# A vision block with routed experts: half 1's routing queued before the first expert slots, and constant matmuls in TensorE's waits

**Profiler page.** How to read it: one execution, slowest core, us unless ns; L and a number is a source line. 1 busy time by engine, 2 the same in 40 slices (tenths; PEclk the granted TensorE clock), 3 DMA queues, 4 the chain that set the end, 5 groups by cost and what they waited for, 6 DMA issues and landing times.

```text
span 144.0 us, 2845 instructions
## 1 busy us (share of the span) xinstructions
PE 100.8 (70%) x970; PEld 92.3 (64%) x970; DVE 78.4 (54%) x269; ACT 65.4 (45%) x197; POOL 59.6 (41%) x73
## 2 busy tenths in 40 slices
PE   0699974945794003079999999968899999996000
PEld 0689944634683001078899999967599999995000
DVE  0003889659558777703897677910754454840032
ACT  2100036348416013925687767563167667774000
POOL 8901130000000087830000077887787877777500
PEclk9999999995599555556999999999999999999755
DMA  4999999999100011137000011139111034101163
GB/s 111 345 371 359 244 172 155 321 370 358 51 0 5 0 37 56 37 84 212 9 0 0 0 42 37 58 81 269 57 59 55 36 109 132 55 36 59 55 179 113
DMA packets 18413, 17.01 MB, mean 118 GB/s; under 512 B 3168, under 2 KB 14592, under 8 KB 18400
## 3 DMA queue, kind: packets, MB, share of 16 engines
q1 hardware_dynamic: 16352, 13.60, 34.9%
q0 software_dynamic: 1472, 3.03, 5.9%
q10 hardware_dynamic: 576, 0.21, 0.6%
HBM read 11.28 MB, written 5.55 MB: 117 GB/s over the span
## 4 chain that ended last, share of the span: by engine, by line
POOL 22%; PE 22%; issue 18%; DVE 16%; DMA 11%; ACT 6%; SPq 2%; POOLq 1%; DVEq 0%; ACTq 0%
POOL pair_y L340 18%; PE bank L357 7%; PE bank L410 5%; POOL sorted_x L321 4%; DMA x_sb<-in_x_t 4%; ACT hid L658 2%; PE bank L492 2%; DMA x_sb<-sorted_x 2%; DMA sorted_x<-n_sb,dest 2%; DMA v_sb<-pair_y 2%; PE bank L364 2%; PE bank L419 2%; DMA pair_y<-v_sb,ids 2%; DVE spread L789 1%; PE bank L390 1%
## 5 line engine op out<-in xcount | busy, mean ns | idle before, releaser
L658 ACT ACTIVATE hid<-bank,wbuf 128x128 f32<-128x128 f32 x120 | 34.2, 369 | 21.7 <-PE bank L492 21.7
L321 POOL DMA_INDIRECT sorted_x<-n_sb,dest x16 | 16.9, 1055 | 55.2 <-DVE dest L854 30.2
L340 POOL DMA_INDIRECT pair_y<-v_sb,ids x30 | 31.4, 1047 | 9.0 <-issue 7.2
L502 PE MATMUL bank<-wbuf,hid 128*128 128x128 f32 x240 | 31.9, 276 | 0.7 <-ACT hid L658 0.7
L492 PE MATMUL bank<-slots_t,wbuf 128*128 128x128 f32 x240 | 31.9, 277 | 0.6 <-DVE slots_t L891 0.6
L492 PEld LDWEIGHTS bank<-slots_t,wbuf 128*128 128x128 f32 x240 | 29.1, 192 | 1.8 <-DVE slots_t L891 1.8
L502 PEld LDWEIGHTS bank<-wbuf,hid 128*128 128x128 f32 x240 | 29.2, 192 | 1.1 <-ACT hid L658 1.1
L886 DVE COPY wbuf<-experts 128x1028 f32 x30 | 21.3, 717 | 12.4 <-PE bank L502 9.0
L357 PE MATMUL bank<-wtok_sb,x_sb 128*128 128x128 f32 x96 | 12.9, 300 | 5.3 <-DMA x_sb<-in_x_t 5.3
L357 PEld LDWEIGHTS bank<-wtok_sb,x_sb 128*128 128x128 f32 x96 | 12.4, 214 | 5.6 <-DMA x_sb<-in_x_t 5.6
L410 PE MATMUL bank<-spread,v_two 128*32 128x128 f32 x128 | 7.3, 421 | 7.5 <-issue 5.8
(11 more groups left out here) (126 smaller groups left out, 118.3 us busy)
## 6 DMA issues: line engine op xcount, KB each, us to landing
experts<-in_w SPq DMA_DIRECT2D x16, 256.0 KB, 5.7
x_sb<-in_x_t SPq DMA_DIRECT2D x7, 384.0 KB, 7.3
sorted_x<-zeros SPq DMA_DIRECT2D x2, 975.0 KB, 16.5
x_sb<-sorted_x SPq DMA_DIRECT2D x2, 780.0 KB, 5.0
v_sb<-pair_y SPq DMA_DIRECT2D x8, 128.0 KB, 2.5
out_tokens<-hbo_sb SPq DMA_DIRECT2D x8, 64.0 KB, 1.7
pair_y<-v_sb,ids POOLq DMA_INDIRECT x30
x_sb<-sorted_x SPq DMA_DIRECT2D x2, 195.0 KB, 2.6
```

The costliest lines, as they stand in the source:

```text
L321: pool.indirect_dma_start(out=sorted_x[half], out_offset=bass.IndirectOffsetOnAxis(ap=dest[:, half, k, j:j + 1], axis=0), in_=n_sb[:, half ...
L340: pool.indirect_dma_start(out=pair_y[half], out_offset=bass.IndirectOffsetOnAxis(ap=ids[:, half, t:t + 1], axis=0), in_=y_sb[:, half, t], ...
L502: last = nc.tensor.matmul(bank[OUT_BANKS[n % 2]][:, 0:D], hid[:, n % 2, c], wbuf[:, n % RING, W2_AT + c * D:W2_AT + (c + 1) * D], start=(c ...
L658: nc.scalar.activation(hid[:, par, c], bank[HID_BANKS[par]][:, c * P:(c + 1) * P], ACT.Gelu, bias=wbuf[:, buf * ROUND + b, B1_AT + c:B1_AT ...
```

**Starting point.**

- median of three runs: 147.25 us
- profiled execution: its time / its span: 145.77 / 144.0 us
- busy: TensorE / VectorE / ScalarE / GpSimd: 70% / 54% / 45% / 41%
- `weighted(0)`, L410 x64: from 35.24, 3.69 us
- VectorE's five masks of half 0, L789: 2.08 us
- one mask on ScalarE, L619 (mean): 0.71 us
- six weight fetches, L886: from 55.91, 4.42 us
- first `up` of the tiles, L492: 67.85 us
- half 1's scatter on GpSimd, L321: from 83.19 us
- one `pair_y` write on GpSimd, L340 (mean): 1.05 us, with 0.30 us between two
- last TensorE matmul ends: 132.38 us

**Task.**

```python
h = patches(x) @ W.T + b                       # 1024 x 768 by 768 x 128
h = h + attention(layernorm(h))                # 8 heads of 16; each image attends to its own 16 tokens
y = layernorm(h)
hn = layernorm(y) * ln_g + ln_b
logits = hn @ w_r.T + b_r                      # 8 experts
top2, idx = top_k(logits, 2); gates = softmax(top2)
hid = gelu(hn @ W1[e] + b1[e])                 # 128 -> 512, exact gelu
out = h + y + sum(gates * (hid @ W2[e] + b2[e]))
```

**Modification.** Half 1's `project`, `router_rows` and `router` are put ahead of `slots(0)` on TensorE, its `rank` after `up(1)`; VectorE's and ScalarE's programs follow that order. Half 1's softmax weights are spread by VectorE and ScalarE (5 and 3 masks; before, 8 on ScalarE). Its normalised rows are made by GpSimd in place of ScalarE, and the first transposed slots are copied by ScalarE in place of VectorE. Matmuls of a constant bfloat16 tile of ones into an unused bank are queued on TensorE in its waits. The changes of waits on semaphores are left out below.

```diff
-P_SHARE = (5, 0)
+P_SHARE = (5, 5)
...
+            def rows_normalised():                     # GpSimd
+                pool.wait_ge(s_roots, 2)
+                for j in range(HG):
+                    g = HG + j
+                    last = nc.gpsimd.tensor_scalar(n_sb[:, g, 0:D], h_sb[:, g], mv[:, j, 0:1], rstd[:, 1, j:j + 1],
+                                                   ALU.subtract, ALU.mult)
+                last.then_inc(s_norm2, 1)
+
             scatter(0)
             base(0)
+            rows_normalised()
             scatter(1)
             base(1)
...
                         if g == 0 and c % (KC // 2) == 0:   # TensorE, patches
+                            if c:
+                                keep_running(7, 2)
                             pe.wait_ge(s_wtok[2 * c // KC], 16)
...
+                    if g == 0:
+                        keep_running(7, 2)
+
+            def keep_running(to, count):
+                for _ in range(count):
+                    nc.tensor.matmul(bank[to][:].rearrange("p (g t) -> p g t", t=P), ones[:],
+                                     ones[:].unsqueeze(1).to_broadcast([P, HG, P]), start=True, stop=True)
...
+            pe.wait_ge(s_pool, 3)
+            keep_running(7, 9)
             patches(0)
...
             centre_router()
+            keep_running(0, 6)
             pe.wait_ge(s_p, 1)
             transposes(bank[3], weights_of(0), s_pT)
             project_v(1)
+            keep_running(1, 7)
             weighted(0)
...
             rank(0)
+            pe.wait_ge(s_vp, 2)
+            keep_running(0, 28)
             pe.wait_ge(s_p, 2)
             transposes(bank[4], weights_of(1), s_pT)
+            keep_running(0, 10)
             weighted(1)
+            project(1)
+            pe.wait_ge(s_ptc, 2)
+            keep_running(4, 5)
+            router_rows(1)
+            keep_running(4, 2)
+            router(1)
             slots(0)
-            project(1)
             up(0)
             for n in range(1, HALVES * TILES):
...
                 up(n)
+                if n == 1:
+                    rank(1)
                 down(n - 1)
-                if n == ROUND - 1:
-                    router_rows(1)
-                if n == ROUND:
-                    router(1)
-                if n == 2 * ROUND - 1:
-                    rank(1)
...
             attended(1)                                # ScalarE
+            to_router(1)
+            slots_transposed(0, 0)
             expert_round(0, 0, first=True)
-            to_router(1)
-            rows_normalised(1)
             expert_round(1, 1)
...
             place(0)                                   # VectorE
-            once_normalised(0)
             below_maximum(1)
             over_sum(1)
+            once_normalised(0)
+            spread_weights(1)
...
             for n in range(RING):
                 fetch(n, n, first=True)
-            dve.wait_ge(s_cols, 16)
-            transposed(0, 0)
             residual(1)
             twice_rooted(1)
+            choose(1)
+            place(1)
+            dve.wait_ge(s_cols, 16)
             transposed(1, 1)
             pair_ids(0)
             once_normalised(1)
             for b in range(ROUND):
                 fetch(RING + b, b)
-            choose(1)
             transposed(2, 0)
-            place(1)
```

More of the change, by code:

```diff
@@ L629, in to_router, with rows_normalised, slots_transposed @@
                 nc.scalar.activation(hh_t[:, half], bank[1 + half][:], ACT.Identity).then_inc(s_hht, 1)
[L631 to L637, removed]
+            def rows_normalised():
+                act.wait_ge(s_roots, 1)
+                for g in range(HG):
+                    last = nc.scalar.activation(n_sb[:, g, 0:D], h_sb[:, g], ACT.Identity, scale=rstd[:, 1, g:g + 1],
+                                                bias=shift[:, g:g + 1])
                 last.then_inc(s_norm2, 1)
+            def slots_transposed(r, buf):
+                act.wait_ge(s_st, r + 1)
+                nc.scalar.activation(slots_t[:, buf], bank[SLOT_BANKS[buf]][:, 0:ROUND * P], ACT.Identity,
+                                     scale=cols_sb[:, 2:3], bias=cols_sb[:, 3:4]).then_inc(s_slt, 1)
             def gate_tanh(half):
@@ L677, in _ @@
             to_router(0)
-            rows_normalised(0)
+            rows_normalised()
             exponentials(1)
@@ L808, in twice_rooted @@
                 inverse_root(var[:], work[:], rstd[:])
-                nc.vector.scalar_tensor_tensor(shift[:], mv[:, :, 0], -1.0, rstd[:, 1], ALU.mult,
-                                               ALU.mult).then_inc(s_roots, 1)
+                if half == 1:
+                    dve.sem_inc(s_roots, 1)
+                if half == 0:
+                    nc.vector.scalar_tensor_tensor(shift[:], mv[:, :, 0], -1.0, rstd[:, 1], ALU.mult,
+                                                   ALU.mult).then_inc(s_roots, 1)
             def once_normalised(half):
@@ L970, in _ @@
                 fetch(RING + b, b)
-            choose(1)
             transposed(2, 0)
-            place(1)
             dve.wait_ge(s_texp, 2)
-            fetch(RING + ROUND, ROUND)
+            for b in range(ROUND):
+                fetch(RING + ROUND + b, ROUND + b)
             transposed(3, 1)
-            for b in range(1, ROUND):
-                fetch(RING + ROUND + b, ROUND + b)
             for b in range(ROUND):
```

**Estimate beforehand.** One chain through TensorE, VectorE and ScalarE bounds the kernel up to the first expert tile, then TensorE paces the 30 tiles. Gains of 2.5 + 1.7 + 1.3, plus up to 1 from routing, taken as 6.2, gave 141.0 us, range 138.0 to 144.5.

**Outcome.** The edit saved 3.7% of the run time.

The changed kernel takes 140.07 us (median of four runs, 139.70 to 140.21) against 146.55 us for the kernel before beside it: a ratio of 0.963 (95% interval 0.959 to 0.967). The medians lie 6.5 us apart, by the ratio it is some 5.4 us, and the profiled executions (140.21 and 145.77 us) have spans of 138.4 and 144.0 us, 5.6 apart.

A forecast was written before the change was run, and what follows sets the result against it.

The forecast's parts named there:

- The sum, 6.2 us: Whole kernel: 2.5 at the first `down`, 1.7 of slots' wait, 1.3 at the end, up to 1 more from routing.
- The clock: TensorE's weighted sums of both halves: if constant matmuls hold the clock, each gets about 1.65 us shorter.
- The masks: Half 1's softmax weights: five masks on VectorE beside three on ScalarE end about 3 us sooner than eight on ScalarE.
- I keep about 2.5 at the first `down`: Before the tiles: of some 7 us won by the end of weighted(1), waits for half 1's routing leave about 2.5.
- The way to no gain, constant matmuls that overrun: Ahead of half 1's weights: at 0.49 us each, 28 constant matmuls take 13.7 in a 6.6 gap; time near 148.
- The loop and the end: Expert tiles: the 1.7 us slots' wait goes, about 0.9 of routing leaves; at the end GpSimd's 1.3 us lateness goes.

**Why the prediction was right, and which of its steps were not.**

The forecast was 141.0 us in a range of 138.0 to 144.5, faster; measured were 140.07 us against 146.55 (ratio 0.963, interval 0.959 to 0.967). The sum, 6.2 us, lies between the 5.4 that the ratio gives and the 6.5 between the medians, but two of its terms were off, one too large by 2.1 us and one too small by 1.1, so that the total came so near is in part luck.

**The main cause is the earlier routing of half 1, in room that masks and clock had made.** From the first `down` to the end of the last it is 58.7 us in place of 62.4, and the span ends 10.1 us after that in place of 11.6: together 5.2 of the 5.6 us by which the spans of the profiled executions differ. Every trace with the new order showed this (58.7 to 59.2, and 10.1 to 10.3), none with the old order did (62.4 to 62.7, and 11.6 to 11.7). Masks and constant matmuls alone, with the old order, gave a ratio of 0.995 (0.987 to 1.004). With one of the parts beside it taken away, the new order gave less: 143.28 us (ratio to before 0.984) with the eight masks on ScalarE, and 143.64 (0.976) without the constant matmuls in half 1's waits. Without any constant matmul it was 140.95 us once and 145.2 or more three times, so what all of them are worth is open. The order without masks and constants, and the moves of half 1's normalised rows to GpSimd and of the first slots' copy to ScalarE, were not run by themselves. The order costs some 5 us ahead of the tiles: from the end of half 1's attention to the first `up` it is 7.3 us after (59.26 to 66.56) and 1.9 before (65.77 to 67.69). Masks and clock win 6.5 us up to the end of half 1's attention (0.5 of it ahead of the scores, and 1.0 by half 0's normalisation, which VectorE now makes behind half 1's softmax). So the parts work as one change: masks and constants alone won nothing, and the order lost 3.2 us without the masks and 3.6 without the constants in half 1's waits.

**The clock: right.** The weighted sums of the two halves took 3.64 us each before, at a granted clock of 0.50 (1.2 GHz, half the full 2.4), and 1.95 each after, at 1.00, with constant matmuls queued ahead of them: 1.7 each, as forecast. The section "What's actually happening" of the page "TensorE: Matmul & The Clock Gate" of the Trainium skill says that "the default state is throttled, and activity releases the throttle"; the trace agrees, as before the change the clock stood at 0.50 through a stretch of 14.5 us ahead of half 1's weighted sum in which TensorE was busy for 1.1, and after it rose from 0.50 to 0.98 at 50.2 us, after some 5 us of constant matmuls.

**The masks: right.** From the end of the weights' transposes to the weighted sum it was 5.78 us before and 2.9 after; with eight masks on ScalarE again the kernel took 143.28 us, some 3 more.

**"I keep about 2.5 at the first down": wrong.** This step took some 7 us won by the end of half 1's attention and let the routing cost 4.5. The attention was through 6.5 us sooner (0.5 of it won ahead of the scores), but the way to the first `up` grew by 5.4 and that from there to the first `down` by 0.8, so 0.4 us were kept. Two things made it more than 4.5. The residual of half 1 stood behind VectorE's six copies of expert weights, as the step says, but they took 5.19 us, one of them 2.17 in place of 0.68, and ended 1.15 us after TensorE was through with half 1's projection (62.29 against 61.14). And the tiles started slowly: the first 16 records of `up` took 3.06 us against 1.95, and the first `down` 1.70 against 1.16, as the granted clock fell to 0.50 from 67.5 to 70 us, after TensorE had been busy for 2.7 of the 4.5 us up to 66.5.

The step also left out half 0's slots, though these did not hold the changed kernel. The rows go out by eight GpSimd writes of 1.0 us, 0.3 apart, and come back by a load. Before the change the load was issued at 62.50 us and took 2.6, so it landed near 65.1, just ahead of the 65.7 at which TensorE asked, and no wait showed. With the old order kept and TensorE done at 57.7 us, it stood 7.8 us for them. In the changed kernel they landed near 64.0 (61.13 and 2.9), and the routing fills this time, until 65.4 us.

**The way to no gain, constant matmuls that overrun: half right, and without its price.** The 28 ahead of half 1's weights were taken for 6.9 us (0.245 each) in a gap of 6.6. They took 8.55: up to 50.2 us the clock was 0.50, and the weights' transposes waited 2 us for them. With 16 in their place the transposes came 1.6 us sooner, and the kernel took 140.73 us, not less: the slots held it for 2.58 us, behind a scatter write of 3.30 us in that execution. Only with both, 16 constants and four scatter writes for half 0 in place of eight, which leaves out its second-choice rows, did it take 138.96.

**The loop and the end: right in kind, the loop too small.** 1.7 for the wait for half 1's slots and 0.9 of routing were forecast in the loop, 3.7 measured: 1.70 and 1.4 by the timeline before, and 0.60 of a wait for transposed slots of half 1 that was overlooked. Half 1's scatter, forecast some 13 us earlier, started 10.6 earlier (72.57 against 83.19 us), and that was enough for the wait to go. The end was forecast at 1.3 and was 1.5: before the change GpSimd's last write started 1.70 us after the last row copy had ended, with the change 0.28.

Not settled: why the kernel without constant matmuls took 140.95 us once and over 145 three times, what the overrun of the 28 costs in a run in which the slots come early, and how far the long scatter writes made the slots' waits of the experiments.

**What to carry to other kernels.**

Ahead of a speed-up on one chain, look for when the other input of the next stage arrives, though no wait for it shows: here, in the old order, masks and clock won nothing, as TensorE then stood for slots that had come just in time; the gain came when other work was put into that wait. Work moved out of a full loop is worth its own time and the waits it caused there, and the interval from the loop's first to its last instruction shows this in every trace here, also where the total scatters. Constant matmuls that keep the clock up are to be counted at the half clock at which they may begin (one each 0.43 us against 0.21 here), or they stand ahead of the work they were to serve.

**What the runs showed of the hardware.**

One of half 0's eight scatter writes, of 0.96 to 1.2 us in the traces before and after, took 3.3 to 4.2 us in five of the six other traces with eight writes (2.05 in the sixth), while VectorE ran the masks and the copies of expert weights. GpSimd's timeline of the kernel with the old order, masks and 16 constants, and VectorE's in the same stretch:

```profile
53.34 0.96 POOL L321 DMA_INDIRECT sorted_x<-n_sb,dest  x1 [0.30 <-issue]
54.60 4.24 POOL L321 DMA_INDIRECT sorted_x<-n_sb,dest  x1 [0.31 <-issue]
59.15 1.01 POOL L321 DMA_INDIRECT sorted_x<-n_sb,dest  x1 [0.30 <-issue]
```

```profile
53.48 2.22 DVE L806 TENSOR_SCALAR spread<-pt_sb,mask 128x512 f32<-128x512 f32 x5
55.63 3.71 DVE L903 COPY wbuf<-experts 128x1028 f32 x6
```

The long write begins during the masks and ends among the copies. The section "SBUF: two separate sides" of the page "SBUF — State Buffer" of the Trainium skill says that GpSimd can't write its DMA descriptors while VectorE holds the port pair that they share, as a float32 copy within SBUF can; the trace fits, but in the profile after the same copies ran beside writes of 1.2 us at most, and no run took them apart. It is argued, not shown.

VectorE's instructions, too, were long beside GpSimd's. In the kernel after, GpSimd adds `h_sb` and `z_sb` while VectorE copies expert weights, and the copy that started at 58.4 us took 2.17 us. Both engines' timelines, and the six copies (shortest, median and longest in ns):

```profile
57.17 5.19 DVE L922 COPY wbuf<-experts 128x1028 f32 x6
58.71 1.28 POOL L329 TENSOR_TENSOR hbo_sb<-h_sb,z_sb 128x512 f32<-128x512 f32 x1
```

```profile
L922 DVE COPY wbuf<-experts x6: 678/682/2168, 57.2 to 61.7; 128x1028 f32 x6
```

With four scatter writes the same addition, at 53.81 us, met the masks, and one of these took 1.28 us where the median was 0.48. In the other seven traces it came after the six copies, and none of these took over 0.70 us. That the addition makes them long is argued from this, and no run moved it.

The constant matmuls themselves gave the two clocks side by side in one row of work, in stretches of TensorE in the kernel after: busy us (x records), then the granted clock.

```profile
47.00:49.00 2.00, 2.00 (x6) 0.50 0.00 0
...
52.00:54.00 2.00, 2.00 (x12) 1.00 0.19 60
```

The counts take in records that the ends of a stretch cut, and the transposes' first in the second. From one start to the next it was 0.43 us at 0.50 (ten from 45.6 to 49.5 us) and 0.21 at 1.00 (fourteen from 50.8 to 53.6).
